# A four-layer graph network: short products filled to 128 rows, degree turns moved, row sums for centring, uneven last columns

**Profiler page.** How to read it: one execution, slowest core, us unless ns; L and a number is a source line. 1 busy time by engine, 2 the same in 40 slices (tenths; PEclk the granted TensorE clock), 3 DMA queues, 4 the chain that set the end, 5 groups by cost and what they waited for, 6 DMA issues and landing times.

```text
span 88.5 us, 1210 instructions
## 1 busy us (share of the span) xinstructions
PE 84.2 (95%) x396; PEld 64.6 (73%) x396; DVE 65.8 (74%) x153; ACT 55.4 (63%) x109; POOL 8.0 (9%) x29
## 2 busy tenths in 40 slices
PE   5999999999999999999999999999999999999970
PEld 3784579688857888898888886788888875676830
DVE  0695999999999899969999998389996017054050
ACT  4669799789888499945899993399700006315200
POOL 6868000000000000000000000600000000000000
PEclk9999999999999999999999999999999999999997
DMA  1897999999999940000660199970000000000003
GB/s 33 212 350 253 387 402 387 388 389 383 370 260 365 387 155 0 0 0 6 217 258 0 34 346 376 383 282 0 0 0 0 7 0 0 0 0 0 0 0 118
DMA packets 8468, 14.94 MB, mean 169 GB/s; under 512 B 1036, under 2 KB 1548, under 8 KB 8463
## 3 DMA queue, kind: packets, MB, share of 16 engines
q1 hardware_dynamic: 8317, 14.74, 47.8%
q10 hardware_dynamic: 146, 0.13, 0.5%
HBM read 14.61 MB, written 0.26 MB: 168 GB/s over the span
## 4 chain that ended last, share of the span: by engine, by line
PE 93%; DVE 2%; issue 1%; ACT 0%; DVEq 0%
PE ps_t L727 17%; PE ps_o L703 5%; PE ps_g L741 4%; PE ps_a L753 4%; PE ps_s L941 2%; PE ps_o L884 2%; PE ps_o L883 2%; PE ps_s L703 2%; PE ps_a L871 2%; PE ps_o L885 2%; PE ps_a L872 2%; PE ps_a L884 2%; PE ps_o L876 2%; PE ps_a L883 2%; PE ps_o L871 2%; PE ps_a L876 2%
## 5 line engine op out<-in xcount | busy, mean ns | idle before, releaser
L502 DVE TENSOR_TENSOR w_lo<-w,w_hi 128x1024 fp32r<-128x1024 f32 x20 | 23.3, 1217 | 0.0
L323 ACT CAST w_hi<-w 128x1024 fp32r<-128x1024 f32 x20 | 19.9, 1071 | 0.0
L727 PE MATMUL ps_t<-pair_oh,type_n 128*128 128x512 f32 x64 | 16.8, 405 | 0.0
L727 PEld LDWEIGHTS ps_t<-pair_oh,type_n 128*128 128x128 f32 x64 | 11.7, 188 | 3.1 <-issue 0.5
L457 ACT ACTIVATE r<-r,neg_mean 128x256 f32<-128x256 f32 x1 | 0.5, 508 | 10.1 <-DVE neg_mean L668 10.1
L484 DVE TENSOR_SCALAR pair_oh<-iota,keys 128x512 fp32r<-128x512 f32 x16 | 6.7, 481 | 0.0
L317 ACT ACTIVATE type_n<-type_oh,norm_hl 128x256 fp32r<-128x256 f32 x14 | 6.2, 501 | 0.6 <-DVE type_oh L489 0.6
L496 DVE TENSOR_SCALAR type_n<-iota,keys,norm_hl 128x256 fp32r<-128x256 f32 x18 | 6.2, 405 | 0.0
L306 POOL TENSOR_TENSOR r<-h_hl 128x256 f32<-128x256 f32 x2 | 1.4, 738 | 47.4 <-DVE h_hl L649 47.4
L703 PE MATMUL ps_o<-zeros 128*128 128x256 bf16 x20 | 4.5, 420 | 1.1 <-DVE zeros L513 1.1
L703 PEld LDWEIGHTS ps_o<-zeros 128*128 128x128 bf16 x20 | 2.8, 147 | 2.2 <-DVE zeros L513 1.1
(11 more groups left out here) (295 smaller groups left out, 186.9 us busy)
## 6 DMA issues: line engine op xcount, KB each, us to landing
w<-in_conv SPq DMA_DIRECT2D x10, 1024.0 KB, 10.5
wkq<-in_wkq SPq DMA_DIRECT2D x4, 256.0 KB, 4.2
wv<-in_wv SPq DMA_DIRECT2D x1, 1024.0 KB, 8.0
w<-in_w SPq DMA_DIRECT2D x1, 1024.0 KB, 7.8
bias<-in_biases SPq DMA_DIRECT2D x1, 256.0 KB, 8.5
out<-h SPq DMA_DIRECT2D x2, 128.0 KB, 1.7
rows<-in_rows SPq DMA_DIRECT2D x1, 132.0 KB
r<-in_x ACTq DMA_DIRECT2D x1, 128.0 KB, 2.4
```

What stands on the lines that cost most here:

```text
L323: act.copy(flat(w_hi[:, c, :]), flat(w[:, c, :])).then_inc(done, 1)
L502: dve.tensor_tensor(flat(w_lo[:, c, :]), flat(w[:, c, :]), flat(w_hi[:, c, :]).bitcast(F32), ALU.subtract).then_inc(done, 1)
L727: last = pe.matmul(ps_t[i][:], type_n[:, c % NORM_RING, j, i * P:(i + 1) * P], pair_oh[:, c, :], start=(c == 0 and j == 0), stop=(c == EC ...
```

**Old kernel.**

- median of 3 runs: 89.94 us (89.92 to 90.11)
- the profiled execution: 90.33 us, span in the profile 88.5 us
- TensorE (PE) busy: 84.2 us, 95% of the span
- VectorE (DVE) busy: 65.8 us, 74%
- ScalarE (ACT) busy: 55.4 us, 63%
- share of PE in the chain of waits: 93%
- granted TensorE clock: 0.994 of full speed
- bytes moved: 14.94 MB, mean 169 GB/s

**Reference program.**

```python
x = x + attention_layer(h, ...)        # layer 0: Wk, Wq, Wv, edge terms, softmax
x = x + two_relational_convs(h, ...)   # layer 1: 4 bases + loop weight, twice (conv 0, conv 1)
# layer 2, low rank
support = (h @ U * s) @ Vt             # U 512x64, Vt 64x512
output  = segment_sum(support[edge_col] * edge_val[:, None], edge_row) + bias
x = x + relu(output)
# layer 3, degree-normalised
norm = dis[row] * dis[col]             # dis = rsqrt(deg)
x = x + relu(segment_sum(norm[:, None] * (h @ W.T + b)[row], col))
```

**Change tried.**

1. The three short products get operands of 128 rows with zeros in the rest: `rows` is loaded with 128 rows, `mass_t`, `low_t` and `vt_w` are cleared ahead, and a `bias_pick` with ones in the two rows of a bias takes the place of `ones_r`. The K=1 bias product of layer 2 stays.
2. The degree transposes leave the first convolution: two run between the convolutions, the third behind the second one.
3. The low-rank layer is centred by `512*x - sum` on VectorE and `sum - 512*x` on ScalarE, without the mean; the clamp at zero (and the sign) moves to the eviction of the transposed halves. `low` and `low_t` are evicted by VectorE instead of ScalarE.
4. The last layer works in 320 and 192 columns instead of 256 and 256.

```diff
+LAST = ((0, 320), (320, 512))
-        vt_w = sb("vt_w", [RANK, D])
+        vt_w = sb("vt_w", [P, D])
-        rows_hl = at("rows_hl", [SPLIT_ROWS, D], F32R, ROWS + 6144)
+        rows_hl = at("rows_hl", [P, D], F32R, ROWS + 6144)
-        mass_t = sb("mass_t", [EV_ROWS, P], F32R)
+        mass_t = sb("mass_t", [P, P], F32R)
-        low_t = sb("low_t", [RANK, P])
+        low_t = sb("low_t", [P, P])
...
+            link(pool.tensor_tensor(pick[:], ident[:, first:second + 1:step], ident[:, first + 1:second + 2:step], ALU.add))
+            pool.tensor_copy(bias_pick[:], pick[:].rearrange("p (k o) -> p k o", o=1).broadcast_to([P, 2, P])).then_inc(S["gate_w_ready"], 1)
...
             high1(1, 1)
-            act.wait_ge(S["norm_turned"], 2)
-            act.copy(adj_t[:], ps_g[:, P:2 * P]).then_inc(S["adj_t_ready"], 1)
-            act.activation(norm_t[:], ps_g[:, 0:P], ACT.Copy, scale=deg[:, 2:3]).then_inc(S["norm_t_ready"], 1)
             high1(2, 0)
             high1(2, 1)
-            act.wait_ge(S["norm_turned2"], 1)
-            act.copy(norm_adj[:], ps_g[:, 2 * P:3 * P]).then_inc(S["norm_adj_ready"], 1)
...
-            spread_of(0, x2)
-            act.wait_ge(S["u_done"], 1)
-            act.wait_ge(S["rstd2"], 1)
-            act.activation(low[:], ps_s[:, 0:RANK], ACT.Copy, scale=rstd[:, 2:3]).then_inc(S["low_ready"], 1)
-            act.wait_ge(S["q_done"], 1)
-            act.activation(low_t[:], ps_x[0:RANK, 0:P], ACT.Copy, scale=smalls[0:RANK, S2:S2 + 1]).then_inc(S["low_t_ready"], 1)
-            spread_of(1, x3)
+            act.wait_ge(S["norm_turned"], 2)
+            act.wait_ge(S["h2t_lo"], 2)
+            act.copy(adj_t[:], ps_g[:, 2 * P:3 * P]).then_inc(S["adj_t_ready"], 1)
+            act.wait_ge(S["deg_inv"], 1)
+            act.activation(norm_t[:], ps_g[:, 3 * P:D], ACT.Copy, scale=deg[:, 2:3]).then_inc(S["norm_t_ready"], 1)
+            act.wait_ge(S["norm_turned2"], 1)
+            act.copy(norm_adj[:], ps_x[:, P:2 * P]).then_inc(S["norm_adj_ready"], 1)
+
+            act.wait_ge(S["x2_ready"], 1)
+            act.activation(cen[:, HALF:D], x2[:, HALF:D], ACT.Identity, bias=tot[:, 0, 0:1], scale=-float(D)).then_inc(S["cen2_high"], 1)
+            act.activation(squares[:], x2[:], ACT.Square, bias=tot[:, 0, 0:1], scale=-float(D), accum_out=ssq[:, 0:1]).then_inc(S["ssq2"], 1)
+            act.wait_ge(S["ssq2"], 1)
+            act.wait_ge(S["eps_ready"], 2)
+            act.activation(std[:, 2:3], ssq[:, 0:1], ACT.Sqrt, bias=eps_d[:], scale=1.0 / D).then_inc(S["std2"], 1)
...
+            a, b = LAST[0]
+            act.activation(y_sb[:, a:b], w3_banks[0][:, 0:b - a], ACT.Copy, scale=rstd[:, 3:4]).then_inc(S["y_low"], 1)
...
+            dve.tensor_copy(mass_t[:], zeros[:, 0:P]).then_inc(S["warm_ready"], 1)
+            dve.memset(eps_d[:], LN_EPS * D * D).then_inc(S["eps_ready"], 1)
+            dve.memset(vt_w[RANK:P, :], 0.0).then_inc(S["eps_ready"], 1)
+            dve.memset(low_t[RANK:P, :], 0.0).then_inc(S["eps_ready"], 1)
...
-            center(0, x2)
+            dve.wait_ge(S["x2_ready"], 1)
+            dve.tensor_scalar(cen[:, 0:HALF], x2[:, 0:HALF], float(D), tot[:, 0, 0:1], ALU.mult, ALU.subtract).then_inc(S["cen2_low"], 1)
+            dve.wait_ge(S["cen2_turned"], 1)
+            dve.tensor_scalar(flat(cen_t[:, 0:2, :]), cen_banks[0][:, 0:HALF], 0.0, None, ALU.max).then_inc(S["cen2_t_ready"], 1)
+            dve.wait_ge(S["cen2_turned"], 2)
+            dve.tensor_scalar(flat(cen_t[:, 2:4, :]), cen_banks[1][:, 0:HALF], -1.0, 0.0, ALU.mult, ALU.max).then_inc(S["cen2_t_ready"], 1)
             dve.wait_ge(S["std2"], 1)
             dve.reciprocal(rstd[:, 2:3], std[:, 2:3]).then_inc(S["rstd2"], 1)
+            dve.wait_ge(S["u_done"], 1)
+            dve.wait_ge(S["rstd2"], 1)
+            dve.tensor_scalar(low[:], ps_s[:, 0:RANK], rstd[:, 2:3], None, ALU.mult).then_inc(S["low_ready"], 1)
+            dve.wait_ge(S["q_done"], 1)
+            dve.tensor_scalar(low_t[0:RANK, :], ps_x[0:RANK, 0:P], smalls[0:RANK, S2:S2 + 1], None, ALU.mult).then_inc(S["low_t_ready"], 1)
...
-            dve.tensor_scalar(y_sb[:, HALF:D], w3_banks[1][:, 0:HALF], rstd[:, 3:4], None, ALU.mult).then_inc(S["y_high"], 1)
+            a, b = LAST[1]
+            dve.tensor_scalar(y_sb[:, a:b], w3_banks[1][:, 0:b - a], rstd[:, 3:4], None, ALU.mult).then_inc(S["y_high"], 1)
...
-                at_rows = slice(ROW_OF_BIAS[k], ROW_OF_BIAS[k] + 2)
-                pe.matmul(conv_acc[k][:], ones_r[at_rows, :], rows_hl[at_rows, :], start=True, stop=False)
+                pe.matmul(conv_acc[k][:], bias_pick[:, k, :], rows_hl[:], start=True, stop=False)
...
-            pe.matmul(ps_s[:], mass_t[:], rows_hl[0:EV_ROWS, :], start=False, stop=False)
+            pe.matmul(ps_s[:], mass_t[:], rows_hl[:], start=False, stop=False)
...
             first_bases(0, "g0_hi", "g0_lo", w0_hi, w0_lo, "w0_lo", 1).then_inc(S["bases0_used"], 1)
+            basis(0, 2, w0_hi, w0_lo, "w0_lo", 3, False).then_inc(S["bases0_used"], 1)
+            basis(0, 3, w0_hi, w0_lo, "w0_lo", 4, True).then_inc(S["conv0_done"], 1)
+
+            bias_rows(1)
             pe.wait_ge(S["norm_cols_ready"], 3)
-            pe.transpose(ps_g[:, P:2 * P], norm_cols[:], ident[:]).then_inc(S["norm_turned"], 1)
+            pe.transpose(ps_g[:, 2 * P:3 * P], norm_cols[:], ident[:]).then_inc(S["norm_turned"], 1)
             pe.wait_ge(S["norm_row_ready"], 1)
-            pe.transpose(ps_g[:, 0:P], norm_row[:], ident[:]).then_inc(S["norm_turned"], 1)
-            basis(0, 2, w0_hi, w0_lo, "w0_lo", 3, False).then_inc(S["bases0_used"], 1)
-            pe.wait_ge(S["adj_t_ready"], 1)
-            pe.wait_ge(S["norm_t_ready"], 1)
-            pe.transpose(ps_g[:, 2 * P:3 * P], norm_t[:], ident[:]).then_inc(S["norm_turned2"], 1)
-            basis(0, 3, w0_hi, w0_lo, "w0_lo", 4, True).then_inc(S["conv0_done"], 1)
-
-            bias_rows(1)
+            pe.transpose(ps_g[:, 3 * P:D], norm_row[:], ident[:]).then_inc(S["norm_turned"], 1)
             aggregate(1, h2_hl, "h2_hi", "h2_lo", "agg1_done")
-            pe.wait_ge(S["norm_adj_ready"], 1)
...
+            pe.wait_ge(S["norm_t_ready"], 1)
+            pe.wait_ge(S["adj_t_ready"], 1)
+            pe.transpose(ps_x[:, P:2 * P], norm_t[:], ident[:]).then_inc(S["norm_turned2"], 1)
             pe.wait_ge(S["ld_rows"], 16)
...
-            pe.matmul(l3_banks[0][:, 0:HALF], norm_adj[:], bias3[:, 0:HALF], start=True, stop=False)
+            pe.matmul(l3_banks[0][:, 0:LAST[0][1]], norm_adj[:], bias3[:, 0:LAST[0][1]], start=True, stop=False)
...
-            for i in range(2):
-                h = slice(i * HALF, (i + 1) * HALF)
+            for i, (a, b) in enumerate(LAST):
                 for c in range(DC):
                     pe.wait_ge(S["cen3_t_ready"], c // 2 + 1)
-                    last = pe.matmul(w3_banks[i][:, 0:HALF], cen_t[:, c, :], w3[:, c, h], start=(c == 0), stop=(c == DC - 1))
+                    last = pe.matmul(w3_banks[i][:, 0:b - a], cen_t[:, c, :], w3[:, c, a:b], start=(c == 0), stop=(c == DC - 1))
                 last.then_inc(S["w3_done"], 1)
```

More of the change, by code:

```diff
@@ L29 @@
 ROW_OF_BIAS = (32, 64)
-SPLIT_ROWS = 66
 MIXC = (2 * BASES + 1) * DSTL
@@ L118, in gnn_stack @@
         u_w = sb("u_w", [P, DC, RANK])
-        vt_w = sb("vt_w", [RANK, D])
+        vt_w = sb("vt_w", [P, D])
         bias_r = at("bias_r", [1, D], F32, ROWS)
         bias3 = sb("bias3", [P, D])
-        rows = at("rows", [SPLIT_ROWS, D], F32, ROWS + 6144)
-        rows_hl = at("rows_hl", [SPLIT_ROWS, D], F32R, ROWS + 6144)
-        rows_hi = at("rows_hi", [SPLIT_ROWS, D], F32R, TILE * 10 + 4096)
+        rows = at("rows", [P, D], F32, ROWS + 6144)
+        rows_hl = at("rows_hl", [P, D], F32R, ROWS + 6144)
+        rows_hi = at("rows_hi", [P, D], F32R, TILE * 10 + 4096)
         head = sb("head", [P, INTS + SMALLS])
@@ L133, in gnn_stack @@
         zeros = sb("zeros", [P, HALF], BF16)
-        ones_r = sb("ones_r", [SPLIT_ROWS, P], F32R)
-        ones = sb("ones", [SPLIT_ROWS, P])
-        low_row = sb("low_row", [SPLIT_ROWS, 1])
+        bias_pick = sb("bias_pick", [P, 2, P], F32R)
+        pick = sb("pick", [P, 2])
+        ones = sb("ones", [1, P])
+        low_row = sb("low_row", [P, 1])
         mix_w = sb("mix_w", [P, MIXC])
@@ L188, in gnn_stack @@
         eps = sb("eps", [P, 1])
+        eps_d = sb("eps_d", [P, 1])
         std = sb("std", [P, 4])
@@ L192, in gnn_stack @@
         tot = sb("tot", [P, 2, 2])
-        neg_mean = sb("neg_mean", [P, 2])
+        neg_mean = sb("neg_mean", [P, 1])
         ssq = sb("ssq", [P, 2])
@@ L206, in gnn_stack @@
             deg_ready deg_std deg_inv norm_row_ready norm_turned norm_t_ready norm_turned2 norm_adj_ready
-            x2_ready mean2 cen2_low cen2_high cen2_turned cen2_t_ready ssq2 std2 rstd2 u_done low_ready q_done low_t_ready
+            x2_ready cen2_low cen2_high cen2_turned cen2_t_ready ssq2 std2 rstd2 u_done low_ready q_done low_t_ready
```

(86 more changed lines are left out.)

**Predicted.** TensorE, with 93% of the chain of waits, was taken as the bound as long as VectorE keeps up. Savings 0.35 + 0.33 + 0.25 = 0.93 us, low-rank layer net 0, gave 89.0; predicted 89.05 us, range 88.7 to 89.5.

**Effect.** Change in run time: -1.0%.

The kernel after took 89.42 us in the median of 20 runs (88.87 to 90.04), the kernel before 90.19 us (89.78 to 90.98) on the same chips. The ratio is 0.990, with an interval of 0.9877 to 0.9923: faster by about 0.9 us (the medians alone differ by 0.77). The profiled execution took 89.08 us, span 87.3 us, at a granted clock of 1.0. The 0.994 of the kernel before plays no part: its clock was at full speed up to 87.4 us, and its last product had ended before 86 us.

The account below looks back on a forecast made before the run.

Parts of the forecast that it names:

- the zero of the low-rank layer: Low-rank layer: losses of about 0.1 and 0.05 us against some 0.15 given back, net 0.
- Short products cost their neighbours: Products before x1: entering and leaving a short product cost about 0.19 us each; filling gives TensorE about 0.77 us.
- VectorE keeps most of it: At x1: VectorE's weight split until 27.44 and its type rows let only 0.35 of the 0.77 us through.
- The three transposes: Degree turns leaving the first convolution, 0.11 us each; two go into the gap before layer 1, saving 0.33 us.
- the third transpose (0.1): Behind the last convolution, ahead of the warming products: about 0.1 us lost.
- the clamp (0.05): Low-rank layer: the clamp that moves into the copies costs 0.05 us more.
- VectorE's evictions: Low-rank layer: VectorE takes two small evictions; with the 192-column bias product this gives some 0.15 us back.
- a narrower bias product: Low-rank layer: 192 instead of 256 columns; with the two evictions on VectorE it gives some 0.15 us back.
- The dropped mean: Low-rank centring: the mean's 0.15 us is not gained, as the warming products already end just as centred halves are turned.
- The last layer: Kernel end: uneven columns make the second scaling, last product and last addition a quarter narrower, together 0.25 us.
- The prediction's strongest way to a slower kernel: Before the second centred half: ScalarE's Identity brings a 1.28 us table load, time 90.3 us; slower had chance 0.05.

**Why the prediction was right.**

The main cause of the measured gain of about 0.9 us (ratio 0.990, 0.9877 to 0.9923) is that the path to the last addition is shorter at three places: 0.28 us ahead of the first convolution, where the products with few rows to contract were filled; 0.39 us from the end of the first-bases products to the second convolution, where three transposes left; and 0.23 us in the last layer, whose second part is narrower. The prediction named these three with 0.35, 0.33 and 0.25 us, in all 0.93, and no net effect for the low-rank layer, where the trace has +0.03. The first three were sized nearly right, and for the reasons given; the zero of the low-rank layer was luck. The time of 89.42 us lies 0.37 above the forecast of 89.05, near the upper end of its range: 0.25 of it because the kernel before took 90.19 us here and not the 89.94 that the forecast started from, the rest in the gain. Part by part:

- **Short products cost their neighbours.** A product with 6 rows to contract took 0.42 us instead of 0.23, and the full-height product behind it 0.43. Filled to 128 rows with zeros they took 0.23 each, and with the filling alone TensorE's stretch ahead of x1 (the node features behind layer 0) fell from 3.08 to 2.31 us: 0.77, as predicted for this product and the two-row one together. The Trainium skill says under "TensorEngine Tiling (Array Packing)", section "Key Properties", that a change of the tiling mode drains TensorE. If a product of 6 rows counts as such a change, the trace agrees: the time appears at entering and at leaving. That it is the drain, and nothing else about a short product, no run here shows.
- **VectorE keeps most of it.** The prediction let 0.35 of the 0.77 through, as a 1.21 us weight split on VectorE ends when it ends. With the filling alone 0.29 us arrived at the first product of layer 1, good to about 0.15, and the kernel took 0.9968 of the time before (0.9934 to 1.0003). x1 itself came 0.19 us sooner relative to VectorE's work, where 0.1 was forecast, and TensorE then waited for VectorE's type rows, as forecast: 0.35 us in the kernel after, 0.17 with the filling alone. When GpSimd took the split over from VectorE, in kernels with and without the filling, the filling shortened TensorE's stretch by 0.56 us and 0.58 arrived, so it is VectorE that holds the rest back. When the split was only put later, the wait moved to the next VectorE result, and both the chain and the time were only 0.12 us below the filling alone.
- **The three transposes: 0.33 was a little low.** The stage gave 0.39, and with the transposes moved alone 0.41. They are 0.11 each; the rest comes from the 24 products around them, which take 5.45 us together instead of 5.53. The two that went between the convolutions cost nothing there: 0.95 us from the last product of one to the first of the next with and without them, as TensorE waits for ScalarE's activation in any case. Alone this part gave 0.9966 (0.9932 to 1.0001).
- **The low-rank layer: no net effect came out, but not by the terms forecast.** The prediction set the third transpose (0.1) and the clamp (0.05) against 0.15 from VectorE's evictions and a narrower bias product. It left out two larger terms that cancel. Filling the product with 64 rows gave 0.11 us: with the filling alone the stretch from the first product with U to the first with W took 5.72 us instead of 5.83. And it counted the bias product that shrinks to 192 columns but not the one that grows to 320: the product behind that one starts 1.60 us into the layer instead of 1.50, with the uneven columns alone as in the kernel after, where the stretch took 5.81. The third transpose cost 0.05 us, not 0.1. The clamp in the copies cost nothing: the copy held the chain for 0.43 us before and 0.44 after. VectorE's evictions won next to nothing: the first took 0.28 us against ScalarE's 0.31, the second 0.34 against 0.36. The dropped mean, 0.15 us, was lost as forecast: the centred half is ready at 72.73 us, and TensorE transposes it at 73.15, behind its own warming products.
- **The last layer: 0.25 forecast, 0.23 found.** Scaling, product and addition of the second part fell from 0.48, 0.70 and 0.42 us to 0.42, 0.59 and 0.36. With the uneven columns alone the stage to the end of the last addition took 5.27 us instead of 5.49. By time alone the part could not be told from nothing (0.9981, 0.9947 to 1.0016).
- **No table load came.** The prediction's strongest way to a slower kernel was a table load for a new ScalarE function. ScalarE's Identity ran in 0.51 us right behind the features that layer 2 reads, as long as the Relu before it, with no load in front; the kernel after has three table loads of 1.28 us, as the one before, the last at 24.68 us.

**What to carry to other kernels.**

In these traces a short contraction in a stream of full-height products costs twice, about 0.19 us when TensorE goes in and as much when it comes out; filling it with zeros is worth it when the zeros can be written in idle time. Count every such product: the one with 64 rows gave 0.11 us that the forecast had not counted, and it hid a loss of the same size. Before counting such a gain in full, look at what the second-busiest engine does at the place where TensorE's result is taken up: an engine busy 74% of the span can still have no room at that one place, and moving its work a little later only moved the wait. Small products that don't have to be early belong where TensorE already waits for another engine; a transpose cost 0.11 us or more in the stream and nothing in the gap between the convolutions.

**What was not expected of the hardware.**

GpSimd as a helper for VectorE: one subtraction of 128x1024 stood on GpSimd for 3.18 us against 1.22 on VectorE, the first 0.9 of them beside a VectorE subtraction from two SBUF tiles. While it ran, a VectorE reduction with two SBUF inputs took 1.53 us instead of 0.29. Without the filling that kernel took 1.0104 of the time before (1.0056 to 1.0151), although it took 1.2 us of work away from VectorE.
